# First stage of an eight-core sequence kernel: the first group's short convolution added up on VectorE from one projection

**Profiler page.** One profiled execution on the slowest core, in us unless ns is written; L12 is line 12 of the kernel. 1 busy time (PEld: TensorE's weight loads), 2 busy tenths in 40 slices (PEclk: granted clock), 3 DMA queues, 4 the chain that ended last, 5 costly groups with the idle time before them and its releaser, 6 DMA issues.

```text
span 381.3 us, 6088 instructions; the slowest of 8 cores (377.3 to 381.3 us)
## 1 busy us (share of the span) xinstructions
PE 351.6 (92%) x2067; PEld 277.7 (73%) x2067; DVE 261.9 (69%) x625; ACT 223.8 (59%) x458; POOL 183.5 (48%) x219
## 2 busy tenths in 40 slices
PE   6899899999999999999999889978789998999983
PEld 2534377676877778787878779867567775999982
DVE  5675789999777636486776776536686875745555
ACT  3888978576889667787452730123457775544310
POOL 2003455577868667696770262213047575635300
PEclk9999999999999999999999999969999998999997
DMA  6783382000000000000000795000300000000001
GB/s 154 178 223 84 74 247 77 0 1 2 1 1 2 0 0 3 1 0 2 0 0 2 212 295 158 0 3 0 113 0 3 0 2 0 3 2 0 2 2 55
DMA packets 18942, 18.07 MB, mean 47 GB/s; under 512 B 2720, under 2 KB 15360, under 8 KB 18784
## 3 DMA queue, kind: packets, MB, share of 16 engines
q1 hardware_dynamic: 18768, 17.62, 16.9%
q10 hardware_dynamic: 144, 0.07, 0.1%
HBM read 17.15 MB, written 0.52 MB: 46 GB/s over the span
## 4 chain that ended last, share of the span: by engine, by line
PE 62%; DVE 17%; issue 4%; ACT 4%; POOL 2%; POOLq 0%; DVEq 0%; ACTq 0%
PE bank L132 7%; PE bank L134 7%; PE bank L133 7%; PE bank L2028 4%; PE bank L2044 4%; PE bank L1924 3%; PE bank L1737 3%; DVE m_hs L1356 2%; PE bank L1044 2%; PE bank L1046 2%; PE bank L1045 2%; PE bank L1845 2%; PE bank L1847 2%; PE bank L1846 2%; PE bank L1748 1%
## 5 line engine op out<-in xcount | busy, mean ns | idle before, releaser
L1221 POOL TENSOR_TENSOR m_hT_low<-m_hs,m_hT_high 128x512 fp32r<-128x512 f32 x63 | 85.3, 1358 | 41.8 <-ACT m_hT_high L1148 41.7
L1356 DVE TENSOR_TENSOR m_hs<-m_hs,bank 128x512 f32<-128x512 f32 x64 | 43.5, 682 | 34.8 <-ACT m_hs L1142 23.1
L1148 ACT CAST m_hT_high<-m_hs 128x512 fp32r<-128x512 f32 x64 | 39.6, 618 | 15.9 <-DVE m_hs L1356 15.9
L1142 ACT ACTIVATE m_hs<-bank 128x512 f32<-128x512 f32 x64 | 38.3, 599 | 11.1 <-PE bank L134 10.9
L2191 ACT ACTIVATE second_work<-bank,kept_bg 128x256 f32<-128x256 f32 x32 | 13.4, 470 | 27.2 <-PE bank L134 27.2
L2462 DVE SCALAR_TENSOR_TENSOR second_work<-bank,kept_bu,second_work 128x256 f32<-128x256 f32 x32 | 14.0, 480 | 18.9 <-ACT second_work L2191 18.8
L1044 PE MATMUL bank<-m_hT_high,down_high 128*128 128x512 f32 x60 | 23.9, 399 | 0.2 <-DVE stage L1364 0.2
L1045 PE MATMUL bank<-m_hT_low,down_high 128*128 128x512 f32 x60 | 23.6, 393 | 0.0
L1046 PE MATMUL bank<-m_hT_high,down_low 128*128 128x512 f32 x60 | 23.6, 393 | 0.0
L2110 ACT ACTIVATE first_work<-bank,l_shift 128x256 f32<-128x256 f32 x32 | 14.8, 477 | 5.7 <-DVE l_shift L2300 5.7
L2028 PE MATMUL bank<-wd,second_work 128*128 128x128 f32 x128 | 17.0, 275 | 1.1 <-DVE second_work L2476 1.1
(11 more groups left out here) (560 smaller groups left out, 1099.4 us busy)
## 6 DMA issues: line engine op xcount, KB each, us to landing
stage<-in_w_gate_dram SPq DMA_DIRECT2D x8, 256.0 KB, 5.5
stage<-in_w_up_dram SPq DMA_DIRECT2D x8, 256.0 KB, 5.7
stage<-in_w_down_dram SPq DMA_DIRECT2D x8, 256.0 KB, 8.0
wg<-in_Wg_dram SPq DMA_DIRECT2D x1, 2048.0 KB, 12.6
wu<-in_Wu_dram SPq DMA_DIRECT2D x1, 2048.0 KB, 20.4
second_work<-in_bd_dram SPq DMA_DIRECT2D x1, 1024.0 KB, 4.9
const<-in_const_dram SPq DMA_DIRECT2D x1, 704.0 KB, 7.1
se<-in_slots_dram SPq DMA_DIRECT2D x1, 512.0 KB, 9.0
```

The source lines that it names most:

```text
L1142: nc.scalar.activation(hs[m % DEPTH][:, :], gate_bank[m % 2][:, :], ACT.Silu).then_inc(s["silu"], 1)
L1148: nc.scalar.copy(hT[m % DEPTH][0][:, :], hu[m % DEPTH]).then_inc(s["hh"], 1)
L1221: nc.gpsimd.tensor_tensor(hT[m % DEPTH][1][:, :], hu[m % DEPTH], hT[m % DEPTH][0][:, :].bitcast(F32), ALU.subtract).then_inc(s["h"], 1)
L1356: v.tensor_tensor(hu[m % DEPTH], hs[m % DEPTH][:, :], up_bank[m % 2][:, :], ALU.mult).then_inc(s["hu"], 1)
```

**Timings so far.**

| | before |
|---|---|
| median of 3 runs | 381.27 us (380.35 to 382.9) |
| profiled execution: its own time | 383.05 us |
| profiled execution: span of the slowest core | 381.3 us (cores 377.3 to 381.3) |
| PE busy | 351.6 us (92%) |
| DVE busy | 261.9 us (69%) |
| ACT busy | 223.8 us (59%) |
| POOL busy | 183.5 us (48%) |
| the chain that ended last | PE 62%, DVE 17%, issue 4%, ACT 4%, POOL 2% |

**Reference program.**

```python
x = x + attn0(layernorm(x)); x = x + ffn0(layernorm(x))      # ffn0: dense mixture of 8 experts
x = x + attn1(layernorm(x)); x = x + ffn1(x)                 # attn1: delta rule, ffn1: soft mixture

def attn0(x, Wi, conv_w, conv_b, Wg, bg, forget_base, Wo):   # 256 tokens, DIM 128, HID 192, K 4
    gate, u = split(x @ Wi.T)
    u = depthwise_causal_conv(u, conv_w) + conv_b            # four taps over time, per channel
    forget, inp = split(u @ Wg.T + bg)
    alpha = exp(-8 * softplus(forget_base) * sigmoid(forget))
    beta = sqrt(1 - alpha**2 + 1e-6)
    h[t] = alpha[t] * h[t-1] + beta[t] * sigmoid(inp[t]) * u[t]
    return (gelu(gate) * h) @ Wo.T
```

**Modification.** The depthwise convolution of F is done after the projection, not inside it: TensorE makes one projection for each half and sequence, ScalarE writes the bias plus the last tap times it, and VectorE adds the other three taps, each a shifted multiply-and-add from PSUM (`tap`), six in all. G keeps its four matmuls, and GpSimd's multiplication for it now waits for two of F's taps. F's gate projection moves ahead of `forget_input`; the fourth part of that and G's turn follow the first three. The biases, the forget base and the taps as columns come in one transfer on ScalarE's queue; the rows of taps come last. One 32x1280 copy on ScalarE (`select(2)`) and VectorE's low parts of expert 1 move to later places.

```diff
--- before.py
+++ after.py
@@ -577,7 +577,8 @@
 
         wi, wg, wo = sb("wi", 2 * HID), left["wg"], left["wo"]
         taps = sb("taps", TAPS * HID)
-        cb, bg, fb = sb("cb", 2, HC), sb("bg", 4, HC), sb("fb", 2, HC)
+        columns = sb("columns", 8 + 2 * TAPS, HC)
+        cb, bg, fb, cw = columns[:, 0:2], columns[:, 2:6], columns[:, 6:8], columns[:, 8:]
         sp, ones, scratch = sb("sp", 10, HC), sb("ones", 1), sb("scratch", 8)
         quarter, hbg, rate = left["quarter"], left["hbg"], left["rate"]
         warm = ctx.enter_context(nc.sbuf_tensor("r_warm", [P, STEP], BF16))
@@ -593,15 +594,14 @@
         F, G = groups
         turn_bank = banks[0], banks[3]
         F.proj, G.proj = (banks[0], banks[3]), (banks[7], banks[4])
-        F.fg_bank, G.fg_bank = (banks[3], banks[0], banks[1], banks[2]), (banks[7], banks[6], banks[1], banks[6])
+        F.fg_bank, G.fg_bank = (banks[7], banks[1], banks[2], banks[7]), (banks[7], banks[6], banks[1], banks[6])
         for B in groups:
             B.quarter, B.hbg, B.rate, B.wg, B.fg_ps = quarter[0:HC, :], hbg, rate, wg, left["fg_ps"]
-        fb_in, ident_in, wi_in, loaded, soon_in = (sem(n) for n in ("fb_in", "ident_in", "wi_in", "loaded", "soon_in"))
-        taps_in = [sem(f"taps_in{c}") for c in range(2)]
+        columns_in, ident_in, wi_in, gate_in, taps_in, loaded, soon_in = (sem(n) for n in ("columns_in", "ident_in", "wi_in", "gate_in", "taps_in", "loaded", "soon_in"))
         x_in = [sem(f"x_in{i}") for i in range(3)]
-        names = "minus warm spA spB spC spD spE spF hbg one padz taps xn xT_ps xT u_ps u proj_ps gelu quarter out_ps xadd xn_next"
+        names = "minus warm absolute softplus sp hbg one padz taps xn xT_ps xT u_ps scaled tap u proj_ps gelu quarter out_ps xadd xn_next"
         s = {n: sem(n) for n in names.split()}
-        loads = [(cb[:, :], A["conv_b"]), (bg[:, :], A["bgl"]), (wg[:, :], A["Wgl"]), (wi[:, 0:HID], A["Wi"][:, 0:HID]), (wo[:, :], A["Wol"])]
+        loads = [(wg[:, :], A["Wgl"]), (wo[:, :], A["Wol"])]
         ident = cst(const, 0)
         WARM = 18
 
@@ -611,13 +611,11 @@
                 for q in range(2):
                     sync.dma_start(tile3(X[:, q * SEQ:(q + 1) * SEQ], 2), A["x"][q * SEQ:(q + 1) * SEQ, :].rearrange("(t p) d -> p t d", p=P)).then_inc(x_in[q], 16)
                 sync.dma_start(wi[:, HID:], A["Wi"][:, HID:]).then_inc(wi_in, 16)
-                for c in range(2):
-                    at = slice(c * TAPS * HC, (c + 1) * TAPS * HC)
-                    sync.dma_start(taps[:, at], A["conv_rows"][:, at]).then_inc(taps_in[c], 16)
                 sync.dma_start(tile3(X[:, STEP:]), A["x"][STEP:, :].rearrange("(t p) d -> p t d", p=P)).then_inc(x_in[2], 16)
-                sync.dma_start(fb[:, :], A["forget"]).then_inc(fb_in, 16)
+                sync.dma_start(wi[:, 0:HID], A["Wi"][:, 0:HID]).then_inc(gate_in, 16)
                 for dst, src in loads:
                     sync.dma_start(dst, src).then_inc(loaded, 16)
+                sync.dma_start(taps[:, :], A["conv_rows"]).then_inc(taps_in, 16)
                 sync.wait_ge(loaded, 16 * len(loads))
                 for e in range(STAGES):
                     staging.load(sync, A, e)
@@ -636,9 +634,9 @@
                     p.memset(B.xT[:, :, 0:TAPS - 1], 0.0).then_inc(s["padz"], 1)
                 p.memset(left["exponent"][:, :], -0.5).then_inc(s["minus"], 1)
                 pool.wait_ge(wi_in, 16)
-                pool.wait_ge(s["xn"], 1)
+                pool.wait_ge(taps_in, 16)
+                pool.wait_ge(s["tap"], 2)
                 for c in range(2):
-                    pool.wait_ge(taps_in[c], 16)
                     of_half = taps[:, c * TAPS * HC:(c + 1) * TAPS * HC].rearrange("p (k h) -> p k h", k=TAPS)
                     p.tensor_tensor(of_half, of_half, wi[:, HID + c * HC:HID + (c + 1) * HC].unsqueeze(1).to_broadcast([P, TAPS, HC]), ALU.mult).then_inc(s["taps"], 1)
                 pool.wait_ge(F.s["y"], 2)
@@ -651,6 +649,7 @@
             def _(act):
                 a = nc.scalar
                 act.dma_start(ident, A["const"][:, 0:P]).then_inc(ident_in, 16)
+                act.dma_start(columns[:, :], A["columns"]).then_inc(columns_in, 16)
 
                 def load_set(n, function):
 
@@ -675,6 +674,11 @@
                 def add_bias(B, c):
                     act.wait_ge(s["u_ps"], 2 * B.g + c + 1)
                     a.activation(B.half(B.u, c), B.bank[1 + c][0:HC, :], ACT.Identity, bias=cb[:, c:c + 1]).then_inc(s["u"], 1)
+
+                def scale_bias(c):
+                    act.wait_ge(s["u_ps"], c + 1)
+                    a.activation(F.half(F.u, c), F.bank[1 + c][0:HC, :], ACT.Identity, bias=cb[:, c:c + 1],
+                                 scale=cw[:, (c + 1) * TAPS - 1:(c + 1) * TAPS]).then_inc(s["scaled"], 1)
 
                 def gelu(B):
                     for c in range(2):
@@ -690,24 +694,23 @@
                 norm.square_root(act, nc, 1)
                 copy_turned_sequence(0)
                 copy_turned_sequence(1)
+                act.wait_ge(columns_in, 16)
+                for c in range(2):
+                    scale_bias(c)
+                norm.square_root(act, nc, 2)
                 a.preload_act_table_set("natural_log_exp_and_others")
-                act.wait_ge(s["spA"], 1)
-                a.activation(sp[:, 2:4], sp[:, 0:2], ACT.Exp, scale=-1.0).then_inc(s["spB"], 1)
-                act.wait_ge(s["spC"], 1)
-                a.activation(sp[:, 6:8], sp[:, 4:6], ACT.Ln).then_inc(s["spD"], 1)
-                load_set(3, ACT.Sqrt)
-                norm.square_root(act, nc, 2)
-                act.wait_ge(loaded, 16 * len(loads))
+                act.wait_ge(s["absolute"], 1)
+                a.activation(sp[:, 2:4], sp[:, 0:2], ACT.Exp, scale=-1.0).then_inc(s["softplus"], 1)
+                act.wait_ge(s["absolute"], 2)
+                a.activation(sp[:, 6:8], sp[:, 4:6], ACT.Ln).then_inc(s["softplus"], 1)
                 load_set(4, ACT.Exp)
-                add_bias(F, 0)
                 select(0)
-                add_bias(F, 1)
+                act.wait_ge(s["sp"], 9)
+                act.wait_ge(s["hbg"], 1)
+                for c in range(3):
+                    F.decay(act, nc, c, c)
                 copy_turned(G)
-                select(2)
-                act.wait_ge(s["spF"], 7)
-                act.wait_ge(s["hbg"], 1)
-                for c in range(4):
-                    F.decay(act, nc, c, c)
+                F.decay(act, nc, 3, 3)
                 load_set(5, ACT.Sqrt)
                 act.wait_ge(s["quarter"], 1)
                 F.square_root(act, nc)
@@ -716,6 +719,7 @@
                 add_bias(G, 0)
                 staging.high(act, a.copy, 2)
                 add_bias(G, 1)
+                select(2)
                 load_set(6, ACT.Exp)
                 staging.high(act, a.copy, 3)
                 for c in range(2):
@@ -738,14 +742,13 @@
                         last = nc.tensor.transpose(part(B.bank[0], t), part(XN, B.g * TPI + t), ident)
                     last.then_inc(s["xT_ps"], 1)
 
-                def convolve_sequence(q):
+                def project_sequence(q):
                     pe.wait_ge(s["xT"], q + 1)
-                    pe.wait_ge(s["taps"], 1)
-                    for k in range(TAPS):
-                        last = mm(F.bank[1][0:HC, q * SEQ:(q + 1) * SEQ], taps[:, k * HC:(k + 1) * HC], F.xT[:, q, k:k + SEQ],
-                                  start=k == 0, stop=k == TAPS - 1)
-                    if q:
-                        last.then_inc(s["u_ps"], 1)
+                    pe.wait_ge(wi_in, 16)
+                    for c in range(2):
+                        last = mm(F.bank[1 + c][0:HC, q * SEQ:(q + 1) * SEQ], wi[:, HID + c * HC:HID + (c + 1) * HC], F.xT[:, q, TAPS - 1:], start=True, stop=True)
+                        if q:
+                            last.then_inc(s["u_ps"], 1)
 
                 def convolve(B, c):
                     pe.wait_ge(s["xT"], B.g + 2)
@@ -765,20 +768,20 @@
                 pe.wait_ge(ident_in, 16)
                 for q in range(2):
                     turn_sequence(q)
-                for q in range(2):
-                    convolve_sequence(q)
-                convolve(F, 1)
-                turn(G)
+                    project_sequence(q)
+                pe.wait_ge(gate_in, 16)
+                project(F)
                 pe.wait_ge(loaded, 16 * len(loads))
                 pe.wait_ge(s["u"], 2)
-                for c in range(4):
+                for c in range(3):
                     forget_input(nc, F, c)
-                pe.wait_ge(F.s["tanh"], 2)
-                project(F)
+                turn(G)
+                pe.wait_ge(F.s["tanh"], 1)
+                forget_input(nc, F, 3)
                 convolve(G, 0)
+                pe.wait_ge(F.s["tanh"], 4)
                 project(G)
                 convolve(G, 1)
-                pe.wait_ge(F.s["tanh"], 4)
```

(80 more changed lines are left out.)

**Forecast.** No one engine was taken to bound the first 44 us, but a chain over TensorE, ScalarE and VectorE; the rest, TensorE busy 92% of the span, keeps its length. 381.3 minus about 1.5 gave 379.8 us, range 377.7 to 382.6.

**Effect.** The edit hardly moved the run time (+0.38%).

The changed kernel takes 383.47 us (median of 18 runs, 382.7 to 384.27) and the kernel before 381.75 us in the same comparison (18 runs); the ratio is 1.0038, 95% interval 1.0025 to 1.0051. So it is slower by 0.4%, where 379.8 us was forecast. The profiled execution took 383.78 us; its cores have spans of 379.5 to 381.3 us, with a median of 380.2 us. In the kernel before the cores have 377.3 to 381.3 us, with a median of 378.3 us: the slowest cores of the two profiles end alike, the others do not.

The account below looks back on a forecast made before the run.

Parts of the forecast that it names:

- The convolution on VectorE: First 44 us: six added VectorE multiply-adds, about 0.68 us each, some 4.1 us; about 1 us more if GpSimd slows them.
- The tokens' second normalisation: Ahead of the gate matmuls: two tiles taking 1.84 us should shrink towards a third with GpSimd held back.
- The earlier start of the gate matmuls: First stage, TensorE: u whole at 16 to 17 us, gate matmuls 1.5 to 2.5 us sooner than 18.43 us.
- The sum: Whole kernel: 381.3 minus about 1.5 us, with ScalarE reaching the stage's end about 1.0 to 1.8 us sooner.
- the strongest way to the other side: Before the gate matmuls: TensorE idles 3 to 4 us, clock falls, costing 3.5 us, about 383.2 us; no separate chance.
- The likeness that misled: Against a clock fall: before, the clock stayed at 1.00 over a stretch with 0.57 us of TensorE work in 3 us.
- The end of the stage: Near 43 us ScalarE decides, its shift starting at 42.51 us; it should get there about 1.0 to 1.8 us sooner.

**Why the prediction was wrong.**

The main cause of the measured outcome is TensorE's clock, which falls after a gap of 3.76 us that the change leaves in front of the gate matmuls (TensorE's products with Wg). With this gap filled by matmuls that nobody reads and nothing else altered, the first matmul of the dense mixture, the stage behind the changed one, starts 3.4 us sooner, and the kernel is even with the kernel before (ratio 0.999, interval 0.9971 to 1.0008) instead of 0.4% slower (1.0038, interval 1.0025 to 1.0051). A second gap, at the boundary of the two stages, brings a smaller loss. With both gaps filled the changed kernel is 0.5% faster than the kernel before (0.9948, interval 0.993 to 0.9965).

- **The convolution on VectorE: right in time.** The six multiply-adds were put at about 4.1 us, and took 2.72 and 1.38 us, 4.10 together. The tokens' second normalisation was to shrink from 1.84 us once GpSimd was held back; it takes 0.60. A slowing by GpSimd's tap multiplication was allowed for at 1 us; the multiply-adds were not slowed, but one softplus operation of 96x2 values among them took 0.92 us.
- **The earlier start of the gate matmuls: right as a moment, smaller as a lead.** F's convolved half was to be whole at 16 to 17 us and the gate matmuls 1.5 to 2.5 us sooner than at 18.43 us. They start at 16.50 us on the slowest core, 1.9 us sooner. But 18.43 us was the latest of the eight cores before; between the medians of the cores, 17.91 and 16.93 us, the lead is 1.0 us.
- **The step that failed: that this lead would last to the end of the stage.** The sum, 381.3 less about 1.5 us, counted the matmuls behind the gap at their old rate. The fall of the clock was named as the strongest way to the other side, at 3.5 us, but got no place in the sum or the range: that ended at 382.6 us, below the 383.2 us given for this way (379.8 plus 3.5 is 383.3). That way is what happened. TensorE is idle for 3.76 us before the gate matmuls; the granted clock is 0.50 in 15.5 to 18.4 us and 0.72 in the next 7 us on the slowest core, and below 1.00 there on all eight cores. Twelve gate matmuls take 8.25 us; with the gap filled they take 5.36. The 2.9 us are more than the lead, be it 1.9 or 1.0 us. The Trainium skill, page "TensorE: Matmul & The Clock Gate", section "HAM oscillation — how this bites in real kernels", tells of a kernel whose matmul bursts begin at half rate after the waits between them; the trace agrees, with 3.76 us of idle time and a clock of 0.50 behind it.
- **The likeness that misled.** A stretch of the kernel before, with 0.57 us of matmuls in 3 us and a clock of 1.00, was set against the fall. The new stretch has 0.24 us of matmuls in 3 us, behind 12.5 us, and an idle time of 3.76 us, where the longest of the old one was 2.43 us: there the clock fell on every core.
- **The end of the stage: the direction was wrong.** ScalarE was to reach it 1.0 to 1.8 us sooner. Its last shift (the end of the normalisation that the dense mixture waits for) starts at 43.54 instead of 42.51 us, 1.0 us later, and the dense mixture's first matmul starts at 45.6 instead of 43.4 us (medians of the eight cores). Filling the first gap alone brings it to 42.2 us, ahead of the kernel before, so the clock accounts for the whole of this loss. ScalarE's copy of 32x1280 values, 1.25 us, stood in the prediction as kept but moved; put late in the kernel before, alone, it delayed the dense mixture by 1.0 us.
- **A second fall that the prediction left out.** After the change TensorE is done well ahead of ScalarE and GpSimd and waits 2.5 us at the boundary on six of eight cores, where it waited 1.16 us before. On three of the six the clock then falls to 0.50 for some 3 us (0.89 over 44 to 60 us; 1.00 on all cores before). With the first gap filled the boundary's gap of 2.4 us brought a fall on five of eight cores; with ScalarE's work shortened as well, a gap of 2.7 us brought it on all eight. The kernels with a gap of 0.5 or 1.2 us showed none. Such a fall costs 0.7 us in its place: with the first gap filled, a core with the fall takes 5.41 us from the dense mixture's first matmul to VectorE's first product there, and one without it 4.69. Filling this gap too, with the dense mixture starting at 42.2 us in both cases, took the ratio from 0.999 to 0.9948, which is more than 0.7 us; the rest is not shown to be the second fall's, since the two stood in different comparisons and later falls of the clock, described below, hit four cores in one profile and two in the other.
- **ScalarE's queue, the rival reason, is not the cause.** A load of ScalarE's function table, 1.28 us, does stand before the first tanh, since the table left from the logarithm has no tanh, and it was overlooked. But the recurrence waits for the fourth tanh, and this one waits 1.00 us for TensorE with the load in front of the first and without it. With the load and the late copy both moved away, and the clock left fallen, the kernel took 384.0 us (ratio 1.0091). With the first gap filled, the same edit left the start of the dense mixture at 42.3 us: TensorE's gap grew to 2.69 us and all eight clocks fell.
- **What really stood behind ScalarE was VectorE's moved work.** The prediction priced no cost for the low parts of expert 1 (what is left of its weights when the high part is taken off), which the change moved behind the gating on VectorE. There they run beside GpSimd's own low parts, and an operation of 1.27 us on GpSimd takes 2.24. With them back in their old place, the first gap filled and ScalarE's queue shortened, the dense mixture started at 40.7 us and the ratio was 0.9958 (0.9938 to 0.9978). The Trainium skill, page "SBUF — State Buffer", section "SBUF: two separate sides", says that VectorE and GpSimd share one pair of ports, which one of them holds for a whole instruction; the trace agrees, 2.24 us against 1.27 for the same operation.

How the 1.25 us of the copy, the table load and the low parts share the boundary's 2.5 us gap in the changed kernel as it is was not separated; the runs show each together with others or in the kernel before.

**What to carry to other kernels.**

Work taken from TensorE leaves a hole, and a hole is a cost of its own: after it the matmuls may run at half rate for several microseconds, so price the idle time and the work behind it before counting the start that was gained. If that price is named as the strongest rival, the range has to reach it. A gap can also grow where nothing was changed, at a barrier that TensorE now reaches too early; read the idle time before its first matmul there.

A few matmuls that nobody reads, or a better order of the other engines, close such a gap. The better order also shortens the wait: the dense mixture started at 40.7 us with VectorE's low parts back, and at 42.2 us with matmuls in both gaps. The time of the slowest core did not follow (380.6 and 379.7 us), as that core is the one with a further fall of the clock later on. So compare the cores one by one as well: with eight cores the slowest can be slow for a reason that the change has no part in.

**What was not expected of the hardware.**

- The clock fell on three to eight of the eight cores after gaps of 2.3 to 2.7 us at the stage boundary, with over 5 us of matmuls back to back ahead of them, while the kernel before had an idle time of 2.43 us between 7.57 and 10.00 us on its slowest core, with the clock at 1.00 there. Nor is that place safe: in the kernel before with the copy put late the gap was 2.9 us on one core, and its clock fell. Cores of one execution differ: with the first gap filled, and 2.4 us of idle time at the boundary on all of them, the clock of 44 to 60 us stayed at 1.00 on three cores and was 0.91 to 0.96 on five.
- The clock also fell with no such gap ahead of it. On the slowest core of the kernel before the granted clock is 0.57 over 250 to 258 us and 0.72 over 318 to 324 us, and 1.00 in both stretches on a core that ended 4.0 us sooner. The longest idle time of TensorE in the 10 us ahead of these falls is 1.13 and 0.48 us. A fall in one of these two places went with about 1.6 us. Every kernel here shows such falls on some cores and not on others; the cause is open.
- Two cores of the changed kernel ran at 0.81 of the full clock from about 37 to 51 us while busy. No run was made on it, and its cause is open.
- A multiply-add on VectorE that reads one operand from PSUM was not slowed by GpSimd's operation running beside it (0.68 us each), while a 96x2 operation in SBUF took 0.92 instead of 0.17 us.
- Moving 1.25 us of copy and a table load of 1.28 us out of ScalarE's way started the dense mixture only 0.3 us sooner, and the clock behind the boundary fell on all eight cores instead of three.
